# Moving the low half of the attention weights' split from VectorE to GpSimd, and folding the layer norm's mean into a precomputed product

### What does this kernel compute?

```python
xn = _layernorm(x, axis=-1)
x = x + gnn(xn, edge_index) + mix(xn[None])[0]      # mix: 4 layers
x = x + moe(_layernorm(x, axis=-1)[None])[0]        # 8 experts, top 2

# gnn
agg = jax.ops.segment_sum(h[src], dst, num_segments=N)
z = (1.0 + eps_gin) * h + agg
t = jax.nn.relu(_batchnorm(jnp.dot(z, W1) + b1, g1, bt1))
out = jax.nn.relu(_batchnorm(jnp.dot(t, W2) + b2 + h, g2, bt2))

# mix, for i in range(4)
h = _layernorm(x, ln1_g[i], ln1_b[i])
x = x + _linear_attn(h, Wq[i], Wk[i], Wv[i], Wo[i], bo[i])
h = _layernorm(x, ln2_g[i], ln2_b[i])
x = x + (jax.nn.gelu(h @ W1[i] + b1[i], approximate=False) @ W2[i] + b2[i])
```

### What was edited?

Three things are changed. In the feed-forward steps the low half of the attention weights is no longer made by one VectorE instruction but by `split_a` on GpSimd, in two instructions, behind the step's `rstd(U1)`; that of the last step stands ahead of the last edge gathers. `wa_used`, for which SyncE waits, is now counted up by GpSimd, behind `split_a`, and TensorE waits for the three counts of `wa_split` instead. `rstd` has a third instruction, mean times 1/sqrt, and `norm` on VectorE computes x * RS - MR where it computed (x - mean) * RS.

```diff
--- before.py
+++ after.py
@@ -202,6 +202,7 @@
                 self.MV = sb(f"MV{k}", [TT, TG, 2], F32)
                 self.VE = sb(f"VE{k}", [TT, TG], F32)
                 self.RS = sb(f"RS{k}", [TT, TG], F32)
+                self.MR = sb(f"MR{k}", [TT, TG], F32)
                 self.stats = sem(f"ln{k}_stats")
                 self.moments = sem(f"ln{k}_moments")
                 self.scales = sem(f"ln{k}_scales")
@@ -212,7 +213,7 @@
 
         UX, U1, U2, U3 = Unit("x"), Unit("1"), Unit("2"), Unit("3")
 
...
         S = {n: sem(n) for n in names}
 
         x_loaded = [sem(f"x_loaded{u}") for u in range(2)]
@@ -366,8 +367,10 @@
 
                 hold(pool, U.moments, (u + 1) * TG)
                 pool.tensor_scalar(U.VE[:, :], U.MV[:, :, 1], 1.0, EPS, ALU.mult, ALU.add).then_inc(U.scales, 1)
-                pool.wait_ge(U.scales, 2 * u + 1)
+                pool.wait_ge(U.scales, 3 * u + 1)
                 pool.tensor_tensor(U.RS[:, :], U.VE[:, :], EXPO[:TT, 0:TG], ALU.pow).then_inc(U.scales, 1)
+                pool.wait_ge(U.scales, 3 * u + 2)
+                pool.tensor_tensor(U.MR[:, :], U.MV[:, :, 0], U.RS[:, :], ALU.mult).then_inc(U.scales, 1)
 
 
             pool.memset(EXPO[:, :], -0.5).then_inc(S["consts0"], 1)
@@ -414,11 +417,13 @@
             def split_a(i, g):
 
 
-                hold(pool, S["wa_split"], i + 1)
-                pool.tensor_scalar(STA[:, :], STA[:, :], W_UP, 0.0, ALU.mult, ALU.add).then_inc(S["wa_step"], 1)
-                pool.wait_ge(S["wa_step"], i + 1)
+                hold(pool, S["wa_split"], 3 * i + 1)
+                pool.tensor_scalar(STA[:, :], STA[:, :], W_UP, 0.0, ALU.mult, ALU.add).then_inc(S["wa_split"], 1)
+                pool.wait_ge(S["wa_split"], 3 * i + 2)
                 pool.tensor_tensor(WAs[:, 1, ds(g * WAS, WAS)], STA[:, :], WAs[:, 0, ds(g * WAS, WAS)],
-                                   ALU.subtract).then_inc(S["wa_used"], 1)
+                                   ALU.subtract).then_inc(S["wa_split"], 1)
+                hold(pool, S["wa_split"], 3 * i + 3)
+                pool.sem_inc(S["wa_used"], 1)
 
             def split_b(i, g):
 
@@ -480,6 +485,8 @@
                     rstd(U2, n + 1)
                     gathers(n + 1, range(4, RING))
                     rstd(U1, n + NG)
+                    split_a(n + NG, g)
+                split_a(l * NG + 2 * NG - 1, NG - 1)
                 gathers(l * NG + NG, range(EXTRA))
                 rstd(U1, l * NG + 2 * NG - 1)
 
@@ -689,7 +696,7 @@
 
             with pe.Fori(0, L) as l:
 
-                pe.wait_ge(S["wa_used"], l * NG + NG + 1)
+                pe.wait_ge(S["wa_split"], 3 * (l * NG + NG))
                 pe.wait_ge(S["f2_evac"], l * NG * TG + 1)
                 def turn_k(n, m):
 
@@ -826,7 +833,7 @@
                 aggregate(L * NG, u, (S["f2_evac"], L * NG * TG + 1))
             pe.wait_ge(S["gw_loaded"], 80)
             by_twos(pe, gnn1)
-            pe.wait_ge(S["wa_used"], (L + 1) * NG + 1)
+            pe.wait_ge(S["wa_split"], 3 * (L + 1) * NG)
             by_twos(pe, gnn2)
 
             def turn_r(g, u):
@@ -1244,10 +1251,10 @@
                     v.bn_aggr(U.MV[:, j, :], U.ST[:, j, :]).then_inc(U.moments, 1)
 
             def norm(U, u, src, dst):
-                v.wait_ge(U.scales, 2 * u + 2)
+                v.wait_ge(U.scales, 3 * u + 3)
                 for j in range(TG):
-                    v.tensor_scalar(dst(j), src(j), U.MV[:, j, 0:1], U.RS[:, j:j + 1], ALU.subtract,
-                                    ALU.mult).then_inc(U.h, 1)
+                    v.tensor_scalar(dst(j), src(j), U.RS[:, j:j + 1], U.MR[:, j:j + 1], ALU.mult,
+                                    ALU.subtract).then_inc(U.h, 1)
 
             def ln_lo(U, u, g, pairs=(0, 1, 2)):
                 for i in pairs:
@@ -1586,9 +1593,6 @@
                 st1(3)
                 st1(4)
                 moments(U1, n + NG)
-                v.wait_ge(S["wa_split"], n + NG + 1)
-                v.scalar_tensor_tensor(WAs[:, 1, ds(g * WAS, WAS)], STA[:, :], W_UP, WAs[:, 0, ds(g * WAS, WAS)],
-                                       ALU.mult, ALU.subtract).then_inc(S["wa_used"], 1)
 
             for u in range(EXTRA):
                 one_hot(0, u)
```

More of the change, by code:

```diff
@@ L213, in build @@
         UX, U1, U2, U3 = Unit("x"), Unit("1"), Unit("2"), Unit("3")
-        names = """edge_consts dst_float list_step bn_step xn_hl_hi xn_hl_lo xn_stored z_init ctx_scl fac ctx_turned k_sum consts consts0 prm0_loaded prm_loaded wa_loaded wa_used wa_step wa_split wb_loaded wb_used wb_split k_mm k_max v_hi q_max qv_mm qv_evac q_exp q_sum q_rinv q_norm q_turned q_hi q_lo ke ke_turned kt_hi kt_lo ctx_zero ctx_mm ctx_acc ctx_lo bo_loaded bo_up m_mm m_sum m_hi m_lo ao_mm ao_evac f1_mm g_hi g_lo f2_mm f2_evac eps_ready out_stored held dst_loaded cnt cnt_mm g_list list_ready consts1 bias_step oh_loc oh_done agg_mm agg_add gw_loaded zs z_turned zt t_mm t_evac t_stat bn_mv bn_b xhl_loaded xhl_used th_relu th_hi th_lo y_mm y_evac y_stat r_relu r_turned x1 x_in_loaded x_in_used x_plus mw_loaded mw_used mw_split rw_lo x_tok log_mm log rt comb cbg cb_turned ct cb_mm cb_add e1_mm eg_hi eg_lo e2_mm e_out""".split()
+        names = """edge_consts dst_float list_step bn_step xn_hl_hi xn_hl_lo xn_stored z_init ctx_scl fac ctx_turned k_sum consts consts0 prm0_loaded prm_loaded wa_loaded wa_used wa_split wb_loaded wb_used wb_split k_mm k_max v_hi q_max qv_mm qv_evac q_exp q_sum q_rinv q_norm q_turned q_hi q_lo ke ke_turned kt_hi kt_lo ctx_zero ctx_mm ctx_acc ctx_lo bo_loaded bo_up m_mm m_sum m_hi m_lo ao_mm ao_evac f1_mm g_hi g_lo f2_mm f2_evac eps_ready out_stored held dst_loaded cnt cnt_mm g_list list_ready consts1 bias_step oh_loc oh_done agg_mm agg_add gw_loaded zs z_turned zt t_mm t_evac t_stat bn_mv bn_b xhl_loaded xhl_used th_relu th_hi th_lo y_mm y_evac y_stat r_relu r_turned x1 x_in_loaded x_in_used x_plus mw_loaded mw_used mw_split rw_lo x_tok log_mm log rt comb cbg cb_turned ct cb_mm cb_add e1_mm eg_hi eg_lo e2_mm e_out""".split()
         S = {n: sem(n) for n in names}
```

### What did one profiled run look like?

One profiled execution on the slowest core, in us unless ns is written; L12 is line 12 of the kernel. 1 busy time (PEld: TensorE's weight loads), 2 busy tenths in 40 slices (PEclk: granted clock), 3 DMA queues, 4 the chain that ended last, 5 costly groups with the idle time before them and its releaser, 6 DMA issues.

```text
span 1805.0 us, 41000 instructions
## 1 busy us (share of the span) xinstructions
PE 1523.2 (84%) x11587; PEld 1243.2 (69%) x11587; DVE 1227.3 (68%) x3646; ACT 971.4 (54%) x2287; POOL 718.1 (40%) x805
## 2 busy tenths in 40 slices
PE   0486899979599998959999887999898678999998
PEld 0265788866488876648888565887765566777777
DVE  6888677759677766967775796776554575555555
ACT  6664566645456664545665454555547533454444
POOL 4334666603656651356764236665431130000000
PEclk9999899999899999989999997999998758999999
DMA  5211332310133320023332012388722110000000
GB/s 118 77 31 47 86 85 80 87 27 28 55 82 85 87 78 16 28 61 88 93 87 71 12 33 68 85 76 73 71 72 63 58 57 1 15 0 14 14 15 15
DMA packets 66827, 101.14 MB, mean 56 GB/s; under 512 B 28284, under 2 KB 47762, under 8 KB 66706
## 3 DMA queue, kind: packets, MB, share of 16 engines
q0 software_dynamic: 23424, 63.99, 16.8%
q1 hardware_dynamic: 43282, 35.69, 7.6%
HBM read 93.24 MB, written 6.40 MB: 55 GB/s over the span
## 4 chain that ended last, share of the span: by engine, by line
PE 62%; DVE 14%; ACT 11%; issue 8%; POOL 3%; DVEq 1%; DMA 1%; ACTq 0%; SPq 0%; POOLq 0%
PE FFP L561 25%; PE TM L561 21%; PE TM L637 6%; ACT PT L961 3%; ACT FT L959 3%; PE FFP L790 2%; POOL KV L447 2%; PE PT L711 2%; PE PT L553 2%; DVE X L1509 1%; ACT HID L1023 1%; DVE ST L1514 1%; DVE HID L1415 1%; PE TM L882 1%; PE PT L613 1%
## 5 line engine op out<-in xcount | busy, mean ns | idle before, releaser
L447 POOL DMA_INDIRECT KV<-xn_hl,IDXR x488 | 470.6, 964 | 258.9 <-issue 135.5
L561 PE MATMUL FFP<-FT,WBs 128*128 (+2 forms) x1920 | 288.2, 302 | 18.5 <-DVE FT L1256 16.5
L561 PE MATMUL TM<-WBs,HID 128*125 128x256 f16 x2400 | 282.7, 276 | 11.9 <-DVE X L1509 11.8
L561 PEld LDWEIGHTS TM<-WBs,HID 128*125 128x125 f16 x2400 | 269.7, 139 | 16.4 <-issue 13.7
L561 PEld LDWEIGHTS FFP<-FT,WBs 128*128 128x128 f16 x1920 | 189.2, 99 | 96.6 <-issue 14.3
L959 ACT ACTIVATE FT<-PT,PRM 128x250 f32 (+3 forms) x240 | 133.2, 555 | 208.5 <-PE PT L553 208.5
L1072 ACT ACTIVATE HID<-FFP,PRM 128x375 f16<-128x375 f32 x320 | 168.2, 526 | 135.2 <-PE FFP L561 135.2
L1529 DVE TENSOR_TENSOR HID<-FFP,HID 128x375 f16<-128x375 f32 x320 | 147.4, 480 | 49.1 <-ACT FFP L1074 48.5
L1202 ACT ACTIVATE HID<-FFP,EB 128x375 f16<-128x375 f32 (+1 forms) x160 | 83.7, 523 | 150.6 <-PE FFP L561 150.6
L561 PE MATMUL TM<-KV,HID 128*125 128x256 f16 (+1 forms) x1200 | 154.6, 277 | 5.9 <-DVE X L1840 3.8
L1074 ACT ACTIVATE FFP<-FFP,PRM 128x375 f32<-128x375 f32 x320 | 159.5, 498 | 0.0
(11 more groups left out here) (226 smaller groups left out, 2641.4 us busy)
## 6 DMA issues: line engine op xcount, KB each, us to landing
STB<-in_wb SPq DMA_DIRECT2D x20, 410.0 KB, 3.5
KV<-xn_hl,IDXR POOLq DMA_INDIRECT x488
STA<-in_wa SPq DMA_DIRECT2D x25, 205.0 KB, 2.9
WBs<-in_mw SPq DMA_DIRECT2D x5, 819.5 KB, 4.3
X<-in_x SPq DMA_DIRECT2D x5, 560.0 KB
xn_hl<-KV SPq DMA_DIRECT2D x5, 560.0 KB
QS<-in_x SPq DMA_DIRECT2D x5, 560.0 KB
out<-X SPq DMA_DIRECT2D x5, 560.0 KB
```

The costliest lines, as they stand in the source:

```text
L447: pool.indirect_dma_start(out=GAT[:, r, c, :], out_offset=None, in_=a["xn_hl"], in_offset=bass.IndirectOffsetOnAxis(ap=IDXR[:, r, 2 * c:2 ...
L561: last = pe.matmul(out, lhs(x, k), rhs(y, k), start=(k == 0 and s == 0), stop=(not more and k == chunks - 1 and s == len(PASSES) - 1))
```

### What were the times without the change?

| | before |
|---|---|
| median of 3 runs | 1805.75 us |
| the profiled execution's own time | 1806.72 us |
| its span, first to last instruction | 1805.0 us |
| mean granted TensorE clock | 0.95 |
| PE busy | 1523.2 us (84%) |
| DVE (VectorE) busy | 1227.3 us (68%) |
| ACT (ScalarE) busy | 971.4 us (54%) |
| POOL (GpSimd) busy | 718.1 us (40%) |
| chain that ended last | PE 62%, DVE 14%, ACT 11%, issue 8%, POOL 3% |

### What was predicted before the run?

TensorE was taken as mostly busy, meeting VectorE behind the U2 norm. About 7 us for steps, 4 times 0.27 for rstd, about 1 for last gathers, under 1 back: +8 us, giving 1813 us, between 1801 and 1824.

### Did it help?

The kernel now needs 1.2% more time.

The changed kernel took 1826.92 us (median of 4 runs, 1825.29 to 1832.97) beside 1806.24 us for the kernel before (median of 4). The ratio is 1.0122, with a 95% interval of 1.0096 to 1.0150. Beside the kernel before on another chip it gave 1.0098 (1.0059 to 1.0137). It is about 20 us slower, or 1.2%.

A forecast was written before the change was run, and what follows sets the result against it.

The forecast's parts named there:

- the chain: Feed-forward step: SyncE's release comes only after GpSimd's added work, so weight load, index loads, gathers and U2 norm slip.
- the size of the delay: Feed-forward step: index loads from 539.62 to about 541.1, gathers and U2 norm 1.5 to 2 us later, rstd 0.27 longer.
- where it is paid: Behind the U2 norm: step 1 pays 1.5 to 2 us, steps 2 and 3 nearly absorb it; about 7 us over 4 layers.
- the GpSimd time there as free: Behind the U1 rstd: GpSimd is idle there, so the added some 1.8 us matter only through SyncE's later release.
- the last layer: Behind the last layer: the later gathers cost about 1 us.
- little comes back at the layer's start: Layer's start: TensorE's wait of 2.51 us shrinks, but VectorE starts the last group's norm at most 0.1 us sooner; under 1 us back.
- the work taken off VectorE: End of 20 steps: some 0.6 us less on VectorE, where it next waits for ScalarE; counted as nothing.

### Why was the prediction right in direction and wrong in size?

The prediction was 1813 us, between 1801 and 1824, slower with a chance of 0.64. The change is slower, by 1.2% (1.0122, interval 1.0096 to 1.0150), and 1826.92 us lies outside the range. In the words used below, a step is one of the five parts of a layer's feed-forward phase, counted from 0; its U2 norm is the second layer norm of the next group of nodes, and its U1 norm the next layer's first norm of the step's own group. All moments in a step are counted from its first product.

**The main cause.** The split on GpSimd is what SyncE's next weight load waits for, and that load stands in SyncE's queue ahead of the step's index loads. The index loads went out 2.5 to 4 us later in the step, the gathers and the U2 norm with them, and the gathers then held up GpSimd's work for the U1 norm of the following step. Issuing the index loads ahead of the weight load, with nothing else changed, took the ratio from 1.0122 and 1.0098 (two chips) to 1.0033 (1.0016 to 1.0050). Putting also the layer's last split behind the extra gathers took it to 0.9986 (0.9965 to 1.0007), so as far as the times can tell the two orders hold the whole cost.

**Right: the chain.** The prediction named it: release of SyncE, index loads, gathers, rstd, U2 norm. Index loads that went out at 7.8 us in place of 4.4, and a U2 norm at 32.3 in place of 28.4 (means of steps 2 and 3), are that chain.

**Wrong: the size of the delay.** The prediction put it at 1.5 to 2 us for the index loads. In step 2 of layer 1 it was 3.0 us (7.44 against 4.42): rstd, its third instruction and the split ended 5.70 us after the first product; the weight load went out 0.41 us behind that, and the first index load 1.33 us behind the weight load, where the prediction took 0.6. It expected the U2 norm 1.5 to 2 us later too; the norm came 3.9 us later in steps 2 and 3 and 1.0 us later in step 1. Step 1 was spared by something the prediction had not read: from issue to landing its first index load took 3.1 to 3.5 us before the change, and 1.6 to 1.8 us in the changed kernel.

**Wrong, and the largest: where it is paid.** This is the step of the prediction that failed. It said that step 1 of each layer pays 1.5 to 2 us (0.75 of 2.2 us absorbed, which leaves 1.45), that steps 2 and 3 absorb nearly all of the delay, and counted 7 us for the steps. It was the other way round, and more: step 1 grew from 39.70 to 40.03 us, steps 2 and 3 from 39.71 to 41.07, and steps 1 to 3 of all layers by 10.2 and 10.6 us in two profiles. The prediction gave the delay one place to be paid, behind the U2 norm. There it was absorbed almost whole, though it was twice as long as expected: in steps 2 and 3 TensorE's waits for VectorE's residuals grew from 0.55 to 1.40 us, and the 0.63 us that it had waited ahead of the next step's first product went away, 0.2 us in all. The other 0.94 us are waits inside the first product, which the prediction did not have. For the delay goes round. Late gathers also end late, the next U1 rstd queues behind the last of them, the split behind that rstd, and the next index loads behind the split: in step 3 of layer 1 GpSimd was still issuing gathers when the moments were ready, the rstd ended 0.9 us later than in the step ahead of it, and TensorE waited 1.59 us in its first product. That step took 41.73 us, and another one like it 41.84.

**Missed: the meeting with the U1 norm.** The split runs beside VectorE's U1 norm, which takes 2.37 us in place of 1.71, and the third instruction of rstd starts that norm 0.3 us later. TensorE's first product waits for VectorE right behind it. The prediction had taken the GpSimd time there as free. TensorE needs the norm to be over 5.88 us after the first product; before the change it ended at 5.18, so 0.7 us were free. The longer norm alone takes 0.7 us, and with the index loads first it costs 0.1 us; a norm that is only late (5.04 us, with its length back at 1.70) costs 0.87 us; late and longer, it costs 1.59. This is why the parts don't add. The fold alone (rstd's third instruction and the new norm) gave 1.0018 and lengthened steps 1 to 3 by 1.5 us in all, the split's move alone 1.0036 and 5.4 us, both together 10.2 and 10.6 us (two profiles): in steps 2 and 3 the fold put the norm's end off by 0.5 us and the move by 1.0, both by 1.6, and only what goes beyond 0.7 is paid.

**Open: the 0.3 us of step 1.** Step 1 took 40.03 us in the changed kernel and 40.00 with the index loads first, so its 0.3 us do not come from the index loads. A wait of 0.1 us in the first product is part of it. Neither the fold alone (39.69) nor the move alone (39.76) shows it, and the rest stays open.

**Mis-sized: the last layer.** The prediction counted 1 us for the later gathers behind the last layer. It was 4.5 us (4.2 in the second profile): the last split waits for ScalarE, and 8 gathers wait for the split. TensorE then stood 3.86 us for the last gather, where it had not waited for one before. With the split behind the gathers, 3.0 to 3.3 us of it came back in the profiles (214.7 and 215.0 to 211.7 us).

**Right: little comes back at the layer's start.** The prediction gave under 1 us for it. TensorE's wait of 2.51 us for the weights' low half became one of 2.34, 2.26 and 2.02 us in three layers, with no releaser. The wait's named releaser was only the last of several things that ended together.

**Not isolated: the work taken off VectorE.** The prediction counted nothing for it. Its 11.5 us stood where VectorE next waited for ScalarE, and VectorE's idle time ahead of the low halves of the hidden layer, nearly all for ScalarE, grew from 49.1 to 55.7 us. No run takes this work away without giving it to GpSimd, and the kernel with both orders changed is no faster than the one before.

### What carries over to other kernels?

When work moves to an engine off the critical path, follow the semaphore that it counts up: here a load that nobody was in a hurry for stood in a queue ahead of six that everybody was, and an instruction pair of some 1.8 us, with a rstd 0.3 us longer, made the kernel 20 us slower until two orders were changed. In a loop, ask of every delay where it comes round again, and count the slack in front of each meeting once, not once for each part of the change: here 0.7 us covered either part in most steps, and not both. An idle stretch of an engine is free only if what runs beside it isn't slowed and what stands behind it in every queue isn't late.

### What did the runs show of the hardware?

The same VectorE norm of 5 tiles (125x256, fp32) takes 1.70 us by itself and 2.36 to 2.51 us with GpSimd's fp32 split beside it in the changed kernel, and 1.70 again in the steps in which the split is moved elsewhere. The time is not lost evenly. In step 2 of layer 1 the norms of four tiles took 0.40 to 0.49 us and that of the third 1.00 us: it started 0.16 us behind GpSimd's second instruction (1.01 us) and ended 0.15 us behind its end. The first ended 0.15 us behind the end of GpSimd's first instruction. The second tile's norm, which was under way when GpSimd's second instruction started, took 0.40 us. The Trainium skill, GPSIMD Engine Reference, section 2 (Architecture), says that GpSimd's SBUF read port and write port are shared with VectorE; the trace agrees. GpSimd needs 0.56 and 1.00 us in two instructions for what VectorE did in one of 0.57 us.

The time of TensorE's work varies by itself with the granted clock. The unchanged expert stage took between 315.1 us (clock 0.98) and 325.4 us (0.94) in these profiles, a difference as large as half of the change's whole effect. Two profiles are compared stretch by stretch, with the clock beside each, and not by their spans.
